# Attention heads in pairs: plain scores in two row groups of TensorE, and the odd head's maximum row copied by VectorE

### What does this kernel compute?

```python
qk = (x @ Wqk_w.T + Wqk_b).reshape(b, n, H, E, 2)      # H = 8 heads, E = 16
q = jnp.transpose(qk[..., 0], (0, 2, 1, 3))
k = jnp.transpose(qk[..., 1], (0, 2, 1, 3))
scores = jnp.einsum('bhqd,bhkd->bhqk', q, k)           # 512 x 512 per head, 32 heads
attn = jax.nn.softmax(scores, axis=-1) / jnp.asarray(HEAD_DIM ** 0.5, x.dtype)
out = jnp.einsum('bhsl,bhlv->bhsv', attn, v)
```

### Which lines change?

The plain scores, which serve for the maximum alone, use three of the six products (48 rows in place of 96). The stack of an even head keeps its main products in rows 0 to 47; that of an odd head has them in rows 64 to 111, its other products in rows 16 to 63, and its maximum in rows 0 to 15 (two rows of parts and fourteen of zeros). A round of plain scores is one tile of 128 queries of both heads of a pair, by two matmuls in different rows of PE, into two banks. The rounds run one slot earlier, and the maximum's rows of both heads are made together, in every odd slot: ScalarE copies the even head's, VectorE the odd head's, between its two maxima. The high parts are stored once more, earlier and by themselves, so that a stack can be loaded with two transfers per parity, four in place of three; the transposed scores run over 98 rows (even) or 112 (odd).

```diff
     KX = KS + 3
     KM = KS + 2
     HG = 4
-    LOADS = 2 * 3
+    LOADS = 8
+    ODD0 = 4 * E
+    MAIN = 3 * E
+    KO = ODD0 + MAIN
     VC = 32
     XS = 1024.0
 
...
         rs2 = sb("rs2", [P, TB], F32)
         nmean2 = sb("nmean2", [P, TB], F32)
         mhalf = sb("mhalf", [P, NT], F32)
-        nmax = sb("nmax", [P, 2, TB], F32)
-        nparts = sb("nparts", [P, 2, 2, TB], BF16)
+        nmax = sb("nmax", [P, 2, 2, TB], F32)
+        nparts = sb("nparts", [P, 2, 2, E, TB], BF16)
         rden = sb("rden", [P, TB, HG], F32)
         bmean = sb("bmean", [R, 1], F32)
         gmask = sb("gmask", [P, 8], F32)
...
         def live(u, lag):
             return lag <= u < NU + lag
 
+        def round_of(u, a):
+
+            n = 2 * (u + 1) + a
+            return (n // TB, n % TB, n) if n < NU * 2 else None
+
+        def main_rows(v):
+
+            return slice(ODD0, KO) if v % 2 else slice(0, MAIN)
+
+        def max_rows(v):
+
+            return slice(0, E) if v % 2 else slice(KS, KM)
+
+        def all_rows(v):
+
+            return slice(0, KO) if v % 2 else slice(0, KM)
+
         def group_out(u):
             return u >= OUT_LAG and (u - OUT_LAG) % HG == 0
 
...
         def load_stack(eng, i, h0, h1, signal):
 
             b, x = i // 2, i % 2
-            eng.wait_ge(qk_out[i % 2], 16 * (b + 1))
+            eng.wait_ge(qk_out[i % 2], 32 * (b + 1))
             dst = (qT, kT)[x][:, b * H + h0:b * H + h1, :]
-            for r, n in ((0, 3), (3, 2), (5, 1)):
-                j = (3 - n) * x
-                eng.dma_start(dst[r * E:(r + n) * E],
-                              qkd[b, x, j:j + n].rearrange("j (e h) s -> (j e) h s", h=H)[:, h0:h1, :])\
-                    .then_inc(signal, 16)
+            src = qkd[b, x].rearrange("j (e h) s -> (j e) h s", h=H)
+            for odd in range(2):
+                hs = slice(h0 + odd, h1, 2)
+                main, rest = (ODD0, E) if odd else (0, MAIN)
+                for r, j in ((main, x), (rest, 1 - x)):
+                    eng.dma_start(dst[r:r + MAIN, odd:h1 - h0:2, :], src[j * E:(j + 3) * E, hs, :])\
+                        .then_inc(signal, 16)
 
         block = ctx.enter_context(nc.Block())
 
...
             for g, j in enumerate((0, 1, 2, 0, 1, 0)):
                 sp.dma_start(Bs[g * R:(g + 1) * R, :], Bparts[:, j, :]).then_inc(Bs_in, 16)
             sp.wait_ge(ones2_set, 1)
-            sp.dma_start(kT[KS:KM, :, :], ones2[:, :].unsqueeze(1).broadcast_to([2, NU, S])).then_inc(ones_in, 16)
+            for v in range(2):
+                n = (KM - KS, E)[v]
+                sp.dma_start(kT[max_rows(v), v:NU:2, :],
+                             ones2[0:n, :].unsqueeze(1).broadcast_to([n, NU // 2, S])).then_inc(ones_in, 16)
             sp.wait_ge(chain, 9)
             for j in range(3):
                 sp.dma_start(Ms[KS + j:KS + j + 1, :], bparts[:, j, :]).then_inc(Ms_in, 16)
             sp.dma_start(woT, wo_T).then_inc(wo_in, 16)
+
+            def store_high(i):
+
+                sp.wait_ge(part1_made, i + 1)
+                sp.dma_start(qkd[i // 2, i % 2, 3 * (i % 2)], term(i, 0)).then_inc(qk_out[i % 2], 16)
 
             def store_parts(i):
                 if i < 4:
                     sp.wait_ge(part30_made, i + 1)
                 else:
                     sp.wait_ge(part3_made, i - 3)
-                sp.dma_start(qkd[i // 2, i % 2].rearrange("j p s -> p j s"), part[:, i % 2, :, :])\
+                x = i % 2
+                sp.dma_start(qkd[i // 2, x, 1 - x:4 - x].rearrange("j p s -> p j s"), part[:, x, :, :])\
                     .then_inc(qk_out[i % 2], 16)
 
+            store_high(0)
+            store_high(1)
             store_parts(0)
             store_parts(1)
             for h0, h1, signal in ((0, 2, qk_in0a), (2, 4, qk_in[0]), (4, 8, qk_in0b)):
                 for i in range(2):
                     load_stack(sp, i, h0, h1, signal)
+            store_high(2)
+            store_high(3)
             store_parts(2)
             store_parts(3)
             for i in range(2, 4):
                 load_stack(sp, i, 0, H, qk_in[1])
             for b in range(2, NB):
+                for i in range(2 * b, 2 * b + 2):
+                    store_high(i)
                 for i in range(2 * b, 2 * b + 2):
                     store_parts(i)
                 for i in range(2 * b, 2 * b + 2):
...
             gather(9, 13)
             rstd1(1)
             gather(13, NT)
+            pool.memset(nparts[:, :, :, 2:E, :], 0.0).then_inc(nparts_zero, 1)
             rstd1(2)
 
             def head_slot(u):
-                if live(u, 1):
-                    m, np_ = nmax[:, (u - 1) % 2, :], nparts[:, (u - 1) % 2]
-                    pool.wait_ge(max_made, u * 2)
-                    if u >= 3:
-                        pool.wait_ge(maxrow_ps, u - 2)
-                    pool.tensor_copy(np_[:, 0, :], m).then_inc(nparts_made, 1)
-                    pool.wait_ge(nparts_made, 2 * u - 1)
-                    pool.tensor_tensor(np_[:, 1, :], m, np_[:, 0, :], ALU.subtract).then_inc(nparts_made, 1)
+                if live(u, 1) and u % 2:
+                    p = u // 2
+                    m, np_ = nmax[:, p % 2], nparts[:, p % 2]
+                    pool.wait_ge(max_made, TB * (p + 1))
+                    if p >= 2:
+                        pool.wait_ge(maxrow_ps, p - 1)
+                    pool.tensor_copy(np_[:, :, 0, :], m).then_inc(nparts_made, 1)
+                    pool.wait_ge(nparts_made, 2 * p + 1)
+                    pool.tensor_tensor(np_[:, :, 1, :], m, np_[:, :, 0, :], ALU.subtract).then_inc(nparts_made, 1)
 
                 if u == 1:
                     rstd1(3)
...
                     if live(u, 2):
                         act.wait_ge(scoreT_ps, (u - 2) * TB + k + 1)
                         act.activation(exps(u - 2)[:, k, :], bank(4 + k % 2), ACT.Exp).then_inc(ex_made, 1)
-                    if k == 1 and live(u, 1):
-                        act.wait_ge(maxrow_ps, u)
-                        act.activation(qT[KS:KM, u - 1, :], bank(6)[KS:KM, :], ACT.Copy).then_inc(maxrow_made, 1)
+                    if k == 1 and u % 2 and live(u, 1):
+                        act.wait_ge(maxrow_ps, u // 2 + 1)
+                        act.activation(qT[KS:KM, u - 1, :], bank(6)[KS:KM, :], ACT.Copy).then_inc(maxrow_made[0], 1)
                 if u == 0:
                     copy_stack(2, lowTs, 2 * S, S, 6)
                 for b, m, k in in_unit(u):
...
                                                  op0=ALU.mult, op1=ALU.mult)
                 x.then_inc(tab_step, 1)
 
+            def top(u, a):
+
+                if round_of(u, a):
+                    p, t, n = round_of(u, a)
+                    if t == 0 and p >= 2:
+                        dve.wait_ge(nparts_made, 2 * (p - 1))
+                    dve.wait_ge(score_ps, n + 1)
+                    dve.reduce_max(nmax[:, p % 2, :, t], bank(2 * a, 2), AX.X, negate=True).then_inc(max_made, 1)
+
             def head_slot(u):
                 if 8 <= u < 18:
                     scale_table(u - 8)
...
                     dve.tensor_tensor(ov.rearrange("p t (j e) -> p t j e", j=HG), oq[:, :, :, 0:E],
                                       rden[:, :, :].unsqueeze(3).broadcast_to([P, TB, HG, E]), ALU.mult)\
                         .then_inc(o_made, 1)
-                for a in range(2):
-                    if live(u, 0):
-                        if a == 0 and u >= 2:
-                            dve.wait_ge(nparts_made, 2 * (u - 1))
-                        dve.wait_ge(score_ps, u * 2 + a + 1)
-                        dve.reduce_max(nmax[:, u % 2, 2 * a:2 * a + 2], bank(2 * a, 2), AX.X, negate=True)\
-                            .then_inc(max_made, 1)
+                if u == 0:
+                    top(-1, 0)
+                    top(-1, 1)
+                top(u, 0)
+                if u % 2 and live(u, 1):
+                    dve.wait_ge(maxrow_ps, u // 2 + 1)
+                    dve.tensor_copy(qT[max_rows(u), u, :], bank(6)[max_rows(u), :]).then_inc(maxrow_made[1], 1)
+                top(u, 1)
                 if u == 0:
                     scaled_stack(2)
                     var1(3)
...
             pe.wait_ge(v_made, 1)
             pe.wait_ge(var1_made, 3)
 
+            def scores(u, a):
+
+                if round_of(u, a):
+                    p, t, n = round_of(u, a)
+                    if n >= 2:
+                        pe.wait_ge(max_made, n - 1)
+                    elif a:
+                        pe.wait_ge(res1_made, 3)
+                        pe.wait_ge(v_made, 2)
+                    if n == 0:
+                        pe.wait_ge(qk_in0a, 16 * LOADS)
+                    elif n == TB:
+                        pe.wait_ge(qk_in[0], 16 * LOADS)
+                    elif n == 2 * TB:
+                        pe.wait_ge(qk_in0b, 16 * LOADS)
+                    elif n % (H // 2 * TB) == 0:
```

(85 more changed lines are left out.)

### What did one profiled run look like?

The page is one execution under the profiler, slowest core; times in us unless marked ns, Lnnn a source line. Parts: engine busy times, 40 slices in busy tenths (PEclk is TensorE's granted clock), DMA queues, the critical chain, the costliest instruction groups (busy, mean ns, idle before and its releaser), DMA issues.

```text
span 1413.7 us, 20934 instructions
## 1 busy us (share of the span) xinstructions
PE 1383.5 (98%) x6732; PEld 633.0 (45%) x6732; DVE 976.1 (69%) x1467; ACT 1077.3 (76%) x1175; POOL 378.3 (27%) x485
## 2 busy tenths in 40 slices
PE   8899999999999999999999999999999999999997
PEld 5333353444444444444444444444444444444445
DVE  6888583667766766776776676677667667767767
ACT  2688668787787778778777877877877787787773
POOL 6211153222212212221221221222122122212207
PEclk9999999999999999999999999999999999999999
DMA  4911033111011101101101110110110111012236
GB/s 126 209 18 31 31 150 129 35 45 46 15 45 45 43 31 45 45 15 45 45 32 43 45 36 24 45 45 30 45 45 29 31 45 45 30 45 69 96 119 238
DMA packets 30451, 82.03 MB, mean 58 GB/s; under 512 B 5634, under 2 KB 10051, under 8 KB 29840
## 3 DMA queue, kind: packets, MB, share of 16 engines
q1 hardware_dynamic: 29904, 81.45, 17.7%
q0 software_dynamic: 512, 0.13, 0.1%
HBM read 61.37 MB, written 19.92 MB: 58 GB/s over the span
## 4 chain that ended last, share of the span: by engine, by line
PE 92%; DVE 3%; ACT 2%; DMA 1%; issue 1%; POOL 1%; SPq 0%; DVEq 0%; ACTq 0%; POOLq 0%
PE banks L1480 27%; PE banks L1495 27%; PE banks L1496 27%; PE banks L1415 2%; PE banks L1313 2%; PE banks L1357 2%; PE banks L1300 2%; PE banks L1428 1%; DVE nmax L1032 1%; PE banks L1461 1%; PE banks L1341 1%; PE banks L1413 1%; ACT banks L712 1%; DVE hres L1127 1%; DMA wreg<-wqkv_T 1%
## 5 line engine op out<-in xcount | busy, mean ns | idle before, releaser
L1127 DVE SCALAR_TENSOR_TENSOR hres<-banks,cur,hres 128x512 f32<-128x512 f32 x864 | 630.0, 748 | 317.5 <-PE banks L1480 316.9
L1495 PE MATMUL banks<-xT,wreg 128*128 128x512 f16 x1792 | 679.4, 379 | 2.7 <-ACT banks L712 1.5
L1496 PE MATMUL banks<-xT,wreg 128*128 128x512 f16 x1792 | 679.2, 379 | 0.0
L712 ACT ACTIVATE banks<-banks,cur 128x1024 f32<-128x1024 f32 x392 | 426.6, 1088 | 156.6 <-PE banks L1496 156.1
L1480 PE MATMUL banks<-zT,wreg 128*128 128x512 f16 x1792 | 533.6, 380 | 0.0
L715 ACT ACTIVATE banks<-banks,cur 128x1024 f32<-128x1024 f32 x392 | 426.7, 1089 | 79.5 <-PE banks L1496 79.1
L1495 PEld LDWEIGHTS banks<-xT,wreg 128*128 128x128 f16 x1792 | 175.0, 98 | 225.5 <-DVE sums L1143 9.9
L1480 PEld LDWEIGHTS banks<-zT,wreg 128*128 128x128 f16 x1792 | 175.5, 98 | 206.3
L1496 PEld LDWEIGHTS banks<-xT,wreg 128*128 128x128 f16 x1792 | 175.3, 98 | 205.0
L557 POOL CAST zT<-sums 128x512 f16<-128x512 f32 x112 | 68.5, 612 | 714.0 <-DVE sums L1143 714.0
L559 POOL TENSOR_TENSOR zT<-sums,zT 128x512 f16<-128x512 f32 x112 | 129.6, 1157 | 9.0
(11 more groups left out here) (163 smaller groups left out, 603.2 us busy)
## 6 DMA issues: line engine op xcount, KB each, us to landing
qst<-gu_q SPq DMA_DIRECT2D x56, 512.0 KB, 3.2
qst<-dn_q SPq DMA_DIRECT2D x28, 512.0 KB, 4.5
hkeep<-hres SPq DMA_DIRECT2D x16, 512.0 KB, 2.7
xT<-hkeep SPq DMA_DIRECT2D x8, 512.0 KB, 7.5
out<-xT SPq DMA_DIRECT2D x16, 256.0 KB, 2.4
qkd<-hres SPq DMA_DIRECT2D x8, 384.0 KB, 4.4
wreg<-hkeep SPq DMA_DIRECT2D x5, 512.0 KB, 8.0
out<-wreg SPq DMA_DIRECT2D x10, 256.0 KB, 2.1
```

What stands on the lines that cost most here:

```text
L712: act.activation(bank(0, 2), bank(0, 2), ACT.Copy, scale=cur[:, a, k:k + 1])\
L1127: dve.scalar_tensor_tensor(out=av, in0=ps, scalar=sc, in1=av, op0=ALU.mult, op1=ALU.add)\
L1495: pe.matmul(bank(2 * m + h), w, xT[:, 2 * p + h, k, 0, :], start=(k == 0), stop=False, skip_group_check=k > 0)
L1496: pe.matmul(bank(2 * m + h), w, xT[:, 2 * p + h, k, 1, :], start=False, stop=True, skip_group_check=k > 0)\
```

### What were the times without the change?

| What | Value |
|---|---|
| Median of three runs | 1418.27 us |
| Profiled execution | 1415.56 us, span 1413.7 us |
| PE busy | 1383.5 us (98%) |
| ScalarE (ACT) busy | 1077.3 us (76%) |
| VectorE (DVE) busy | 976.1 us (69%) |
| Mean granted clock of PE | 0.995 |
| Chain that ended last | PE 92%, DVE 3%, ACT 2%, DMA 1% |
| Plain scores, L1300 | 128 matmuls, 35.5 to 154.7 us |
| Maxima, L1032 | 64 reductions, 77.7 us |

### What was predicted before the run?

PE was taken to set the pace of the head stage at 3.26 us per slot. Saving 0.36 us by 32 slots, about 11.5 us, less 1.5 us at the start, gave 10 us less: 1408 us, range 1400 to 1417.

### What happened to the run time?

About level: a run takes 0.48% more time than it did.

The changed kernel takes 1424.71 us, the median of seven runs (1422.17 to 1424.83), against 1418.21 us for the kernel before, also of seven runs (1414.19 to 1418.5). The ratio is 1.0048 with a 95% interval of 1.0038 to 1.0058: it is slower by 6.5 us, where 10 us faster was forecast.

What follows compares the result with a forecast made beforehand.

Steps and rivals of the forecast that it cites:

- Both terms of the forecast: Head stage: 0.36 us less per slot by 32 slots, about 11.5 us won; start: 1.5 us paid back.
- The start, taken as 1.5 us: Before the first scores: more bytes stored, eight loads in place of six, larger fill of ones, costing 1.5 us.
- The row groups, taken as 0.22 us won per pair of plain scores: PE, plain scores: two matmuls streaming together cost about one pass, 0.22 us; two pairs save 0.44 us per slot.
- The condition: PE, plain scores: two matmuls in separate row groups must stream together; no profile row showed this.
- The slot, taken as 2.9 us in place of 3.26: Head stage: PE alone would need about 2.75 us, but waits among engines leave 2.9 us per slot, from 3.26.
- the one saving that came as forecast: PE, maximum's row: eight matmuls per two slots, heads in different column groups, may save another 0.1 us a slot.
- The copy on VectorE between its maxima: VectorE, every other slot: a copy of about 0.6 us waits for PE's row, returning part of each gain as waiting.
- The way to the other side: Head stage: no overlap, PE keeps 3.26 us, waits add 0.1 us a slot, 1422 us; slower by over 0.3%: chance 0.09.

### Why was the prediction wrong?

**The main cause.** Both terms of the forecast failed: 0.36 us less per slot (one slot per head), and 1.5 us more at the start. In the profiles, the 27 slots from 6 to 33 won 2.0 us, where 0.36 us each would have been 9.7, and slot 6 began 9.2 us later. The saving stayed away because changing to row groups and back costs PE about what their overlap wins (below). The kernel became slower because computing heads in pairs puts four maxima in place of two, 4.62 us in place of 2.35, on VectorE in the first slot, ahead of the stack that PE's next projection needs. PE stood 1.11 and 0.74 us for the maxima, its transposes of that stack came 6.4 us after the first plain score in place of 4.4, and from 41 to 58 us its granted clock was 1.2 in place of 2.4 GHz. The same 2.4 us of VectorE put into the kernel before, with nothing else changed, made that kernel 4.6 us slower (1420.56 against 1415.92 us, ratio 1.0039, interval 1.0025 to 1.0052), where the whole change costs 6.5 us (1.0048, 1.0038 to 1.0058). In its profile PE waited 3.48 us for the stack where it had waited 0.96, and from 38 to 46 us its granted clock was 0.71 and 0.50, where it had been 1.00.

**The start, taken as 1.5 us.** The prediction charged the start with more stores, more loads and a larger fill of ones. (The high parts make it a third more bytes stored, 128 KB beside each 384, and not the quarter it said.) PE waited for none of them: from 35 to 75 us its waits are for VectorE and ScalarE, none for a transfer, and the first plain score came behind PE's own filler matmuls. The term that was left out is the order on VectorE, and that a wait of PE costs more than its own length. From the first plain score to slot 6 the changed kernel took 8.1 us longer in the profiles. With discarded matmuls in the first two waits, the profiled execution kept the full clock past 41 us and took 4.0 us longer there: about half of the 8.1 us is the order and half the clock, by that one execution, the fastest of six (1417.09 us; their median is 1421.68). Six kernels were run with the four maxima in the first slot, and in their profiles, one execution each, this stretch grows on the whole with the time at half clock: 33.0 us with 3 us at half clock, 35.8 with 10, 34.7 and 36.7 with 14, 37.1 with 20, 38.3 with 24, against 28.9 us before. The Trainium skill says of this gate ("TensorE: Matmul & The Clock Gate", Part 1) that "the default state is throttled, and activity releases the throttle"; the traces agree in that the fall at 41 us in the changed kernel and the one at 40 us in the kernel with the doubled maxima came behind waits of PE. Not every wait was followed by a fall: PE's 1.46 us at 46 us in the kernel before was not.

**The row groups, taken as 0.22 us won per pair of plain scores.** The condition was met: the two matmuls lie within 0.39 us, so they overlap. But the sum left out that PE goes from 128 rows to row groups and back around every round. Each way costs 0.1 us: the next matmul starts 0.32 us later in place of 0.22, and its weights are loaded only when it starts. A round with the transposed score ahead of it went from 0.66 to 0.64 us. With the plain scores over 96 and 112 rows again, one after the other, slots without group work stayed within 0.02 us and the kernel took 1424.6 us: the row groups brought nothing that can be measured. The Trainium skill gives a reason that fits ("TensorEngine Tiling (Array Packing)", Key Properties): changing the tiling mode drains TensorE. The 0.32 us agree with that; no run here shows the drain by itself.

**The slot, taken as 2.9 us in place of 3.26.** Slots without group work (the dividing of four finished heads) took 3.10 and 3.26 us in turn, 3.18 on average. The 0.16 us of the even slot come from making the maximum's row once per pair, the one saving that came as forecast (0.1 us a slot was said). Over slots 6 to 33 the kernel won 2.0 us in place of 9.7. Making fewer changes of rows, by putting both rounds of a slot together, did not shorten a slot either: those without group work took 3.26 to 3.29 us, and the last transposed score of an odd one waited for ScalarE's exponential to free its bank. So in that order the forecast slot was out of reach even with half of the changes of rows.

**The copy on VectorE between its maxima, feared as a source of waits.** It isn't one of weight: with both copies on ScalarE the kernel took 1423.95 us (ratio 1.0049), and odd slots without group work rose from 3.26 to 3.52 us.

**The way to the other side** was given as row groups that don't overlap, with waits and a later start, at 1422 us. The time was near that, but by another way: the row groups overlap, and the start is lost to VectorE's order and the clock.

**What stays open.** The doubled maxima cost 4.6 us in the kernel before, and the whole change 6.5 us; that they cost as much in the changed kernel is not shown, since there they were neither taken out nor put behind the stack on VectorE. With both rounds of a slot together, the first slot and its four maxima unchanged, the kernel took 1419.86 us, so what follows in the next slots weighs too. The later waits for VectorE and ScalarE are in the trace, but none was removed alone. 0.9 us of the profiled difference was there before any changed work of PE. In the changed kernel's profile the clock fell once more, for 3.4 us at 188 us, while the head stage drained. That costs 1.7 us: the two profiles of eight that have this fall take 61.2 us from slot 33 to the first gate matmul, the six others 59.5. Why it falls there in some executions is not known.

### What carries over to other kernels?

Before two matmuls are put side by side in row groups, look at what stands between such pairs: where every pair is fenced by full-height matmuls, the changes eat the overlap; here one pair took 0.64 us from the matmul ahead of it to the one behind, against 0.66 at full height, and two pairs in a row took 0.86. When work is taken in larger units, follow the first unit through every in-order engine: here the unit doubled what VectorE does before the start can go on, and the loss arose in the start. Where PE runs through a start with many waits, price a wait with the clock that may fall behind it, and compare the granted clock by stretches first, before anything else is explained.

### What did the runs show of the hardware?

That a wait can cost more than itself: 2.4 us of VectorE added to the first slot made slot 6 begin 4.3 us later in the profile (68.97 against 64.63 us), with 10 us at half clock behind a wait of 3.48 us, and the kernel 4.6 us slower. That 3.4 us at half clock while the head stage drained cost 1.7 us (61.2 against 59.5 us for the same way). And that two matmuls over 48 rows each in separate row groups, 512 columns, finish within 0.39 us, the time of one, while each change between them and a matmul over 98 or 112 rows adds 0.1 us to the queue.
